# A two-layer cross-attention kernel with mixture of experts: stage borders without a block of their own, an identity turned on TensorE in pauses, and softmax reciprocals that travel over DRAM

## Chip, cores and metric

One core of a Trainium2 chip runs the whole program. The metric is the device time of one execution in microseconds (us), as the median of several runs.

## Reference

Eight batches of 100 rows of 256 numbers pass through two cross-attention layers, a small feed-forward layer between them, and a mixture of experts at the end. Keys and values of both attentions come from one context of 1444 positions of 128 numbers per batch; there are 16 heads of 128.

```python
x = x + _L0_xattn_ref(_layernorm(x), ctx, mask, Wq, Wk, Wv, Wo)   # 8 key/value heads, masked softmax
x = x + _L0_ffn_ref(_layernorm(x), weight, rram_variation)        # x_q @ (ternary weight + variation)
x = x + _L1_xattn_ref(_layernorm(x), ctx, Wq, Wk, Wv, Wo, gq, gk) # 16 heads, q and k normed (rms)
x = x + _L1_ffn_ref(_layernorm(x), gate, ...)                     # 64 experts, 6 per row, 2 shared
```

Every attention is the same sum: scores = q.k / sqrt(128), softmax over the 1444 positions, times the values, times Wo.

## The kernel before

**Stages.** The program is a sequence of blocks, one a stage, and all engines meet between two blocks. Layer 0: weights are combined (0 to 34 us of the span), queries are made (34 to 77), attention runs (77 to 710). Then a stage called the seam (715 to 1008; names that begin with s_) makes the norms of layer 1's keys, the feed-forward layer and layer 1's combined weights. Layer 1: queries (1008 to 1101), attention (1101 to 1753; the router of the experts runs inside it), experts (1753 to 2094; names with ex_).

**Attention.** The combined weights let scores be taken straight from the context: q (already times Wk, 128 long) against the context. A batch has 1600 columns (head, query), cut into 13 tiles of 128. Step u of a batch computes the scores of tile u in three chunks (L690 to L692, three products each since every operand is split into a high and a low part), their running maximum on DVE (L861), the exponentials on ACT one step later (L1011), their transposes on PE (L710, against an identity), and the split of the turned exponentials into l_e_hi (ACT, L1019) and l_e_lo (DVE, L883). The product with the context (L737 to L742) runs once for each of four groups of columns (tiles 0-2, 3-5, 6-8, 9-12) into one PSUM tile, l_O, in the three steps from the one that is three after the group's last tile. `take_o` (DVE, L910) empties l_O three steps after that and multiplies by the reciprocals of the softmax's sums; until it has, the next group's product may not begin. Projections (L752) follow.

**The reciprocals** are made on DVE one column per tile (128 partitions x 3 or 4; L891, L893, L897 in layer 0 only) two steps after the group's last tile. `take_o` needs them along the free dimension and on all partitions (l_rden_b). In this kernel DVE splits them (CAST L900, difference L902), PE spreads them by products with the identity (`spread_rden`, L721 and L723: two for each tile, 416 in all, ahead of the group's first product with the context), and ACT copies the result from PSUM (`take_rden`, L1027).

**DMA queues.** SP issues nearly everything on queue q1: for the next batch the context (l_ctxT_raw, L325, and l_ctxN_raw), the mask, and the queries in four groups (l_q_raw, L620). ACT turns each group of them into l_q_hi (L987) in its program order, between its exponentials. At the start of layer 0's attention SP first loads 2 MB for the seam (`following.load`: kn_W, kn_raw, ffn_wt, ffn_r). `following.clear` writes zeros over token_rows in DRAM, eight pieces of 1 MB a batch, behind the batch's loads on the same queue. POOL's own queue q0 carries layer 1's rows of key norms (l_side<-r_rows, L339).

**Borders.** The seam's SP stores its key norms (r_rows<-s_rT, L1460) and waits for the last of them; `end_layer` is a block of its own after layer 0 in which POOL clears semaphores. In the queries stages x_hi (ACT, L486) and x_lo (DVE, L529) are made whole before PE begins. POOL's last scatters of layer 1's attention (L1333) carry token copies for the experts.

Of the kernel before, what the change touches and what calls it, by code (L numbers as in the profile page):

```python
# [14 lines left out]
NB = 8  # L15
Q = 100
# [37 lines left out]
class Core:  # L54
# [9 lines left out]

    def begin_stage(self):

        self.outer, self.layer, self.sems = (self.layer, self.sems), ExitStack(), []
# [288 lines left out]
def queries_phase(k, tag, rms, xnT, A_hi, A_lo, ahead, qd, ctxT_in, ctxN_in, mask_in, r_in, Wq, ident, sc_d,  # L356
                  sc_rows):
# [7 lines left out]
    if rms:  # L365
# [3 lines left out]
            sem(n) for n in ("sc_turned", "sc_taken", "sc_stored", "sc_moved", "sc_zero"))  # L369
    kept = ahead.kept  # L370
    n_back, full = NB * TILES_B, TILES_B - 1
    with ExitStack() as k.phase:
# [12 lines left out]
        with nc.Block() as block:  # L385
            @block.gpsimd
            def _(pool):
                pool.memset(ahead.ctxN_raw[:, KB - 1, :], 0.0).then_inc(padded, 1)
                if rms:
                    for tile in range(BUFS):  # L390
                        ahead.load_r(pool, r_in, 0, tile)

            @block.sync
            def _(sp):
# [24 lines left out]
                if rms:  # L419
                    sp.wait_ge(sc_moved, 16 * TILES_B)  # L420

            @block.tensor
            def _(pe):
# [46 lines left out]
            def _(act):  # L470
# [15 lines left out]
                act.activation(x_hi[:], xnT[:].rearrange("p c b q -> p c (b q)"), ACT.Copy).then_inc(xhi_s, 1)  # L486
# [24 lines left out]
            def _(dve):  # L511
# [16 lines left out]
                dve.wait_ge(xhi_s, 1)  # L528
                dve.tensor_tensor(x_lo[:], xnT[:].rearrange("p c b q -> p c (b q)"), x_hi[:],  # L529
                                  ALU.subtract).then_inc(xlo_s, 1)  # L530
# [37 lines left out]
def attention_phase(k, tag, rms, X, xnT, ident, identR, part, ahead, qd, Bw, sc_rows, ctxT_in, ctxN_in, mask_in, r_in,  # L568
                    following, routing, load_shared, spent):
# [15 lines left out]
    rden_split, spread, rden_in, sc_s = sem("rden_split"), sem("spread"), sem("rden_in"), sem("sc_now")  # L585
# [3 lines left out]
    with ExitStack() as k.phase:  # L589
# [10 lines left out]
        den, rden = sb("den", [128, TILES_B, 3]), sb("rden", [128, TILES_B])  # L600
        rden_hi, rden_lo = sb("rden_hi", [128, TILES_B], F32R), sb("rden_lo", [128, TILES_B], F32R)
# [10 lines left out]
        with nc.Block() as block:  # L612
            @block.sync
            def _(sp):
# [6 lines left out]

                if following:
# [6 lines left out]
                for nb in range(1, NB):  # L629
# [7 lines left out]
                    load_q(b, nb, 1)  # L637
                    sp.wait_ge(ctxN_split, 3 * (b + 1))
                    ahead.load_N(sp, ctxN_in[nb])
                    load_q(b, nb, 2)  # L640
                    load_q(b, nb, 3)
                    if following:
                        following.clear(sp, b, NB - 1)
                if load_shared:
                    sp.wait_ge(ctxT_split, 3 * NB)
                    sp.wait_ge(ctxN_split, 3 * NB)
                    load_shared(sp)
                if following:
                    following.wait(sp)
                sp.wait_ge(ctxT_loaded, 16 * NB)  # L650
# [7 lines left out]
            def _(pool):  # L658
                pool.memset(den[:], 1.0).then_inc(zeroed, 1)
                if following:  # L660
                    following.zeros(pool)
                if routing:
# [3 lines left out]
                if rms:  # L666
                    for n in range(BUFS, NB * TILES_B + 10):
# [3 lines left out]
                        if routing:  # L671
                            for rb, copies in routing.steps_at(routing.POOL_AT, n):
                                for i in copies:
                                    routing.scatter(pool, rb, i)

            @block.tensor
            def _(pe):
# [16 lines left out]
                def turn(b, i):  # L694
# [5 lines left out]
                    if c == 0:  # L700
                        for g in range(4):
                            if t == (GROUP_LAST[g] + PRODUCT - 2) % TILES_B and (b > 0 or g < 3):
                                pe.wait_ge(rden_in, 4 * (b if g < 3 else b - 1) + g + 1)
# [9 lines left out]

                def spread_rden(b, g):

                    pe.wait_ge(rden_split, 4 * b + g + 1)
                    pe.wait_ge(elo_s, SLOTS_B * b + 3 * GROUP_LAST[g] + 1)
                    for i in range(len(COLS[g])):
                        rows, kk = min(128, GROUP_W[g] - 128 * i), GROUP_LO[g] // 128 + i
                        out = T_ps[0][:, 128 * i:128 * i + rows]  # L720
                        pe.matmul(out, rden_hi[0:rows, kk:kk + 1].to_broadcast([rows, 128]), identR[0:rows, 0:rows],  # L721
                                  start=True, stop=False)
                        ins = pe.matmul(out, rden_lo[0:rows, kk:kk + 1].to_broadcast([rows, 128]), identR[0:rows, 0:rows],  # L723
                                        start=False, stop=True)
                    ins.then_inc(spread, 1)
# [41 lines left out]
                def rest(b, u):  # L767
                    for g in range(4):
                        i = u - (GROUP_LAST[g] + PRODUCT)
                        if i == 0:  # L770
                            spread_rden(b, g)
# [38 lines left out]
            def _(dve):  # L810
# [76 lines left out]
                def reciprocals(b, g):  # L887
# [3 lines left out]
                    dve.tensor_reduce(rden[:, ks], den[:, ks, :], AX_X, ALU.add).then_inc(rden_s, 1)  # L891
                    dve.wait_ge(rden_s, RD * (4 * b + g) + 1)
                    dve.reciprocal(rden[:, ks], rden[:, ks]).then_inc(rden_s, 1)  # L893
                    if not rms:
                        dve.wait_ge(side_made, 4 * (b + 1))
                        dve.wait_ge(rden_s, RD * (4 * b + g) + 2)
                        dve.tensor_scalar(rden[:, ks], rden[:, ks], seen[:, b % 2:b % 2 + 1], None, ALU.mult)\  # L897
# [1375 lines left out]
```

## Time and profile before

| | us |
|---|---|
| median of 3 runs | 2099.21 (2098.1 to 2100.48) |
| the profiled execution's own time | 2095.86 |
| its span | 2094.1 |
| PE busy in the span | 1977.0 (94%) |
| DVE busy | 1525.0 (73%) |
| ACT busy | 1309.4 (63%) |
| POOL busy | 473.3 (23%) |

All rows below are from the profiled execution. Times are counted from the start of its span. The granted TensorE clock is given as a share of full speed: 1.00 is 2.4 GHz, 0.50 is 1.2 GHz.

### The profile page before, as it was taken

Reading aid. Unit: us, or ns where it says so; the run is one execution under the profiler, and the core shown is the slowest. Engines: PE = TensorE matmul, PEld = TensorE weight load, DVE = VectorE, ACT = ScalarE, POOL = GpSimd, SP = SyncE. Lnnn points to the kernel's source line nnn. Section 1 sums busy time; section 2 is a strip of 40 time slices with the busy share of each in tenths; the row PEclk is TensorE's granted clock in tenths of the full one; section 3 lists DMA queues with packets and bytes.
Section 4 is the critical chain, followed back from the end, with each engine's and each line's share of the span. In section 5 each row is a group of like instructions: output and inputs, shape, how many; then the busy total and the mean of one; then the engine's idle time right before and its main releaser. Section 6 shows DMA issues by size and latency. Waiting matters only on the chain. (4 is left out here: it accounts for less than half of the span.)

```text
span 2094.1 us, 36268 instructions
## 1 busy us (share of the span) xinstructions
PE 1977.0 (94%) x10882; PEld 1691.5 (81%) x10882; DVE 1525.0 (73%) x4585; ACT 1309.4 (63%) x3164; POOL 473.3 (23%) x767
## 2 busy tenths in 40 slices
PE   6899999999999899999698999999999998999992
PEld 5899899899889677888577988888898895677762
DVE  4587887887887498877547888888888874555555
ACT  3676776777777487888347777777777772222220
POOL 0000000000000277776102113223223222233331
PEclk9999999999999999999899999999999998999996
DMA  4454144144230310010417455465465331899995
GB/s 170 170 210 184 45 191 184 54 182 184 66 151 1 122 52 23 24 57 4 137 49 197 142 160 155 141 169 154 143 163 163 114 105 44 256 317 324 309 291 177
DMA packets 131635, 302.89 MB, mean 145 GB/s; under 512 B 19466, under 2 KB 77194, under 8 KB 122634
## 3 DMA queue, kind: packets, MB, share of 16 engines
q1 hardware_dynamic: 105626, 208.67, 30.1%
q0 software_dynamic: 25840, 92.15, 15.6%
q8 instruction: 83, 1.36, 0.3%
q14 instruction: 86, 0.70, 0.1%
HBM read 208.77 MB, written 91.97 MB: 144 GB/s over the span
## 5 line engine op out<-in xcount | busy, mean ns | idle before, releaser
L883 DVE TENSOR_TENSOR l_e_lo<-l_T,l_e_hi 128x512 fp32r<-128x512 f32 (+3 forms) x624 | 369.2, 619 | 207.9 <-ACT l_e_hi L1019 207.7
L1019 ACT ACTIVATE l_e_hi<-l_T 128x512 fp32r<-128x512 f32 (+1 forms) x624 | 317.5, 582 | 301.5 <-PE l_T L710 301.4
L710 PE MATMUL l_T<-ident,l_E 128*128 128x128 f32 (+1 forms) x2496 | 300.3, 269 | 6.1 <-DVE l_e_lo L883 5.5
L1011 ACT ACTIVATE l_E<-l_E,l_negm 128x512 f32<-128x512 f32 (+1 forms) x416 | 298.2, 729 | 10.7 <-DVE l_negm L867 10.6
L710 PEld LDWEIGHTS l_T<-ident,l_E 128*128 128x128 f32 (+1 forms) x2496 | 274.0, 140 | 23.0 <-issue 12.8
L690 PE MATMUL l_S<-l_ctxT_hi,l_q_hi 128*128 128x512 f32 (+3 forms) x624 | 267.8, 429 | 7.2 <-DVE l_mx L861 4.5
L737 PE MATMUL l_O<-l_e_hi,l_ctxN_hi 128*128 128x384 f32 (+1 forms) x704 | 249.9, 355 | 2.1 <-DVE xnT L910 1.3
L739 PE MATMUL l_O<-l_e_hi,l_ctxN_lo 128*128 128x384 f32 (+1 forms) x704 | 242.7, 345 | 0.0
L738 PE MATMUL l_O<-l_e_lo,l_ctxN_hi 128*128 128x384 f32 (+1 forms) x704 | 242.2, 344 | 0.0
L1611 ACT ACTIVATE s_sq<-s_ps 128x512 f32<-128x512 f32 (+1 forms) x364 | 215.5, 598 | 41.6 <-PE s_ps L1524 16.4
L691 PE MATMUL l_S<-l_ctxT_lo,l_q_hi 128*128 128x512 f32 (+3 forms) x624 | 237.8, 381 | 0.0
L692 PE MATMUL l_S<-l_ctxT_hi,l_q_lo 128*128 128x512 f32 (+3 forms) x624 | 237.8, 381 | 0.0
L1683 DVE TENSOR_REDUCE s_ss<-s_sq 128x4 f32<-128x512 f32 (+2 forms) x364 | 185.1, 543 | 47.5 <-POOL s_sq L1498 46.4
L339 POOL DMA_DIRECT2D l_side<-r_rows x224 | 119.3, 539 | 433.8 <-DVE l_mx L861 424.6
L1522 PE MATMUL s_ps<-s_Wh,s_ch 128*128 128x512 f32 (+1 forms) x364 | 149.2, 410 | 9.1 <-DVE s_Wl L1674 7.0
L861 DVE CUSTOM_DVE_ANT_0 l_E<-l_S,l_side,l_sc_now 128x512 f32<-128x512 f32 (+1 forms) x208 | 150.7, 740 | 2.5 <-issue 1.6
L1488 POOL CAST s_ch<-kn_raw 128x128 fp32r<-128x128 f32 x8 | 3.2, 399 | 640.4 <-POOLq L77 636.0
L690 PEld LDWEIGHTS l_S<-l_ctxT_hi,l_q_hi 128*128 128x128 f32 (+1 forms) x624 | 115.4, 185 | 35.1 <-DVE l_mx L861 5.2
L1524 PE MATMUL s_ps<-s_Wh,s_cl 128*128 128x512 f32 (+1 forms) x364 | 143.5, 394 | 0.0
L1523 PE MATMUL s_ps<-s_Wl,s_ch 128*128 128x512 f32 (+1 forms) x364 | 143.2, 393 | 0.0
L2081 DVE COPY ex_hidT<-ex_hid_ps 96x256 f32<-96x256 f32 (+1 forms) x117 | 48.3, 413 | 129.1 <-PE ex_hid_ps L1956 129.1
L1892 POOL DMA_INDIRECT result_rows<-ex_y,ex_to x101 | 97.8, 968 | 187.4 <-ACT ex_y L2026 185.5
(298 smaller groups left out, 4200.4 us busy)
## 6 DMA issues: line engine op xcount, KB each, us to landing
token_rows<-zero SPq DMA_DIRECT2D x56, 1024.0 KB
ex_wgu<-in_wgu SPq DMA_DIRECT2D x101, 352.0 KB, 5.1
ex_wd<-in_wd SPq DMA_DIRECT2D x101, 192.0 KB, 6.8
l_side<-r_rows POOLq DMA_DIRECT2D x32, 564.1 KB, 4.3
ex_rows<-token_rows SPq DMA_DIRECT2D x101, 128.5 KB
l_ctxT_raw<-in_ctxT SPq DMA_DIRECT2D x16, 722.0 KB, 6.8
l_ctxN_raw<-in_ctxN SPq DMA_DIRECT2D x16, 704.0 KB
l_q_raw<-q_rows SPq DMA_DIRECT2D x42, 192.0 KB, 3.9
```

Source lines behind the costliest of these rows:

```text
L690: pe.matmul(out, qh, ctxT_hi[:, lo:lo + w], start=True, stop=False)
L691: pe.matmul(out, qh, ctxT_lo[:, lo:lo + w], start=False, stop=False)
L692: pe.matmul(out, ql, ctxT_hi[:, lo:lo + w], start=False, stop=True).then_inc(scores_ready, 1)
L710: ins = pe.transpose(T_ps[c][0:w, 128 * j:128 * j + rows], E[0:rows, buffer_of(b, t), lo:lo + w], ident[0:rows, 0:rows])
L737: pe.matmul(out, ctxN_hi[:, j, :], e_hi[:, j, lo:lo + w], start=(j == 0), stop=False)
L738: pe.matmul(out, ctxN_hi[:, j, :], e_lo[:, j, lo:lo + w], start=False, stop=False)
L739: ins = pe.matmul(out, ctxN_lo[:, j, :], e_hi[:, j, lo:lo + w], start=False, stop=False)
L883: dve.tensor_tensor(e_lo[:, TB * c:TB * c + n, at:at + rows], T_ps[c][:, 0:128 * n].rearrange("p (j q) -> p j q", j=n)[:, :, 0:rows], e_hi ...
L1011: act.activation(E[0:rows, buffer_of(b, t), lo:lo + w], said, ACT.Exp, bias=negm[0:rows, t:t + 1], accum_out=den[0:rows, kk, c:c + 1]).the ...
L1019: act.activation(e_hi[:, TB * c:TB * (c + 1), at:at + rows], T_ps[c][:, :].rearrange("p (j q) -> p j q", j=TB)[:, :, 0:rows], ACT.Copy).th ...
L1611: act.activation(sq[0:n, M * (i % 2) + m, :], ps[0:n, m, :], ACT.Square).then_inc(sq_s, 1)
L1683: dve.tensor_reduce(ss[0:n, i, HG * m:HG * (m + 1)], sq[0:n, M * (i % 2) + m, :].rearrange("p (h d) -> p h d", h=HG) [:, :, 0:HD if m < 2 ...
```

## The change

- `spread_rden`, `take_rden` and the split of the reciprocals are gone. DVE turns the reciprocals in blocks of 32x32; SP writes them to a small DRAM tensor (four writes of 3 or 4 rows of 128 bytes), waits for them, and reads them back to all partitions (192 or 224 KB). `take_o` waits for that read.
- `following.clear` moves from SP's queue to POOL's, and from the middle of a batch to its first scores.
- The block of `end_layer` is gone; its semaphores are cleared later by POOL. The last 11 stores of key norms move from the seam's SP to POOL in layer 1's queries. The scatters of one batch's tokens move from layer 1's attention to the experts stage.
- x_hi and x_lo are made in halves; PE's first 16 query products (of 32) wait for the first half alone.
- `keep_turning`: PE turns the identity 10 times at the seam's start, 18 times after its last chunk, 6 at its end, 9 at the start of layer 1's queries, and 9 and 6 in the last steps of either attention. Nothing reads the results.

```diff
@@ end_layer
-        with self.nc.Block() as block:
-            @block.gpsimd
-            def _(pool):
-                for s in self.sems:
-                    pool.sem_clear(s)
-        self.layer.close()
+        spent = self.layer, self.sems
         self.layer, self.sems = ExitStack(), []
+        return spent
+def keep_turning(pe, out, ident, n):
+    for _ in range(n):
+        pe.transpose(out, ident[:], ident[:])
@@ queries_phase
+                    for n in (GROUPS_K - 2, GROUPS_K - 1):
+                        store_r(pool, r_in.rearrange("(h b) k -> h (b k)", h=H), rT, n, r_stored)
+                for s in spent:
+                    pool.sem_clear(s)
...
+                if rms:
+                    keep_turning(pe, ps[:, 3, 0:128], ident, 9)
                 pe.wait_ge(xlo_s, 1)
                 for n in range(H):
                     query(n)
+                pe.wait_ge(xlo_s, 2)
...
+                for half in range(2):
+                    xs = slice(HALF * Q * half, HALF * Q * (half + 1))
+                    dve.wait_ge(xhi_s, half + 1)
+                    dve.tensor_tensor(x_lo[:, :, xs], xnT[:].rearrange("p c b q -> p c (b q)")[:, :, xs], x_hi[:, :, xs],
+                                      ALU.subtract).then_inc(xlo_s, 1)
@@ attention_phase, SP
+                def spread(b, g):
+                    n, w, half = len(COLS[g]), GROUP_W[g], g % 2
+                    sp.wait_ge(rden_s, RD * (4 * b + g + 1))
+                    if b > 0 or g >= 2:
+                        sp.wait_ge(o_taken, 4 * b + g - 1)
+                    for i in range(4):
+                        sp.dma_start(rden_d[half].rearrange("(k i r) -> k i r", i=4, r=32)[0:n, i, :],
+                                     rden_T[32 * i:32 * i + n, :]).then_inc(rden_out, 16)
+                    sp.wait_ge(rden_out, 64 * (4 * b + g + 1))
+                    sp.dma_start(rden_b[:, half, 0:w], rden_d[half, 0:w].partition_broadcast(128)).then_inc(rden_in[half], 16)
...
                     load_q(b, nb, 0)
                     load_q(b, nb, 1)
+                    if b > 0:
+                        spread(b - 1, 3)
+                    load_q(b, nb, 2)
+                    spread(b, 0)
                     sp.wait_ge(ctxN_split, 3 * (b + 1))
                     ahead.load_N(sp, ctxN_in[nb])
-                    load_q(b, nb, 2)
                     load_q(b, nb, 3)
-                    if following:
-                        following.clear(sp, b, NB - 1)
+                    spread(b, 1)
+                    spread(b, 2)
+                spread(NB - 2, 3)
@@ attention_phase, POOL
                     following.zeros(pool)
+                    for b in range(NB - 1):
+                        pool.wait_ge(scores_taken, SLOTS_B * b + 1)
+                        following.clear(pool, b, NB - 1)
@@ attention_phase, PE
-                def spread_rden(b, g):
...
                     for u in range(TILES_B, TILES_B + 7):
                         route(TILES_B * (NB - 1) + u)
+                        if u == TILES_B + 1:
+                            pe.wait_ge(scores_taken, SLOTS_B * NB)
+                            keep_turning(pe, S_ps[0][:, 0:128], ident, 9)
                         rest(NB - 1, u)
                         projections(NB - 1, u)
+                    keep_turning(pe, S_ps[0][:, 0:128], ident, 6)
@@ attention_phase, DVE
-                    dve.tensor_copy(rden_hi[:, ks], rden[:, ks]).then_inc(rden_s, 1)
-                    dve.wait_ge(rden_s, RD * (4 * b + g + 1))
-                    dve.tensor_tensor(rden_lo[:, ks], rden[:, ks], rden_hi[:, ks], ALU.subtract).then_inc(rden_split, 1)
+                    if b > 0 or g > 0:
+                        dve.wait_ge(rden_out, 64 * (4 * b + g))
+                    dve.transpose(rden_T[:], rden_now[:]).then_inc(rden_s, 1)
...
-                    dve.wait_ge(rden_in, 4 * b + g + 1)
+                    dve.wait_ge(rden_in[g % 2], 16 * (2 * b + g // 2 + 1))
@@ seam_phase, PE
+                keep_turning(pe, r_ps[:, 0:128], ident, 10)
...
+                    if i == CH:
+                        pe.wait_ge(sq_s, M * CH)
+                        keep_turning(pe, ps[:, 0, 0:128], ident, 18)
...
+                keep_turning(pe, ps[:, 0, 0:128], ident, 6)
@@ experts, POOL
+                for i in range(TOPK):
+                    routing.scatter(pool, LAST - 1, i)
```

SP, first batch of layer 0's attention, before: the loads for the seam, the next batch's loads, and at the end the eight clears (token_rows<-zero).

```order
L1378 DMA ffn_r<-in_rramT 128x512
L325 DMA l_ctxT_raw<-in_ctxT 128x1444
L334 DMA l_mask_u<-in_mask 128x1444
L620 DMA l_q_raw<-q_rows 128x384 x2
L328 DMA l_ctxN_raw<-in_ctxN 128x11x128
L331 DMA l_ctxN_raw<-in_ctxN 36x128 x3
L620 DMA l_q_raw<-q_rows 128x384
L620 DMA l_q_raw<-q_rows 128x448
L1389 DMA token_rows<-zero 128x2048 x8
```

The same place in the changed kernel, where rden_rows is the DRAM tensor of the reciprocals:

```order
L1402 DMA ffn_r<-in_rramT 128x512
L331 DMA l_ctxT_raw<-in_ctxT 128x1444
L340 DMA l_mask_u<-in_mask 128x1444
L640 DMA l_q_raw<-q_rows 128x384 x3
L649 DMA rden_rows<-l_rden_T 3x32 x4
L652 DMA l_rden_b<-rden_rows 128x384
L334 DMA l_ctxN_raw<-in_ctxN 128x11x128
L337 DMA l_ctxN_raw<-in_ctxN 36x128 x3
L640 DMA l_q_raw<-q_rows 128x448
L649 DMA rden_rows<-l_rden_T 3x32 x4
```

The third group of queries now stands ahead of the context rows, the reciprocals' writes and reads stand between the loads, and the clears are gone from this queue. On POOL the changed kernel has them at the start of the same stage, the first eight behind the first taken scores alone:

```order
L699 MEMSET l_den 128x39
L1405 MEMSET zero 128x2048
L1413 DMA token_rows<-zero 128x2048 [waits next_zeroed,l0_scores_taken]
L1413 DMA token_rows<-zero 128x2048 x7
L1413 DMA token_rows<-zero 128x2048 [waits l0_scores_taken]
L1413 DMA token_rows<-zero 128x2048 x7
```

Before, POOL issued no DMA in this stage; a pair of these rows is one batch.

PE between the scores of a step and the second group's product with the context, before:

```order
L690 MATMUL l_S<-l_ctxT_hi,l_q_hi 128x420
L691 MATMUL l_S<-l_ctxT_lo,l_q_hi 128x420
L692 MATMUL l_S<-l_ctxT_hi,l_q_lo 128x420
L721 MATMUL l_T<-identR,l_rden_hi 128x128
L723 MATMUL l_T<-identR,l_rden_lo 128x128
L737 MATMUL l_O<-l_e_hi,l_ctxN_hi 128x384
```

In the changed kernel the L721 and L723 rows are absent, and the product follows the scores. At the end of layer 0's attention PE has turns that were not there:

```order
L769 MATMUL l_O<-l_e_lo,l_ctxN_lo 128x448
L779 MATMUL l_Y<-l_B,xnT 100x256 x5
L107 MATMUL l_S<-ident 128x128 x6
L632 UNCONDITIONAL_BRANCH
L1538 UNCONDITIONAL_BRANCH
L107 MATMUL s_rps<-ident 128x128 x10
L1549 MATMUL s_ps<-s_Wh,s_ch 128x512
```

The 6 and the 10 turns of the identity stand on either side of the border (the two branches), ahead of the seam's first product.

## Rows read from the trace of the kernel before

**Rows 1.** Windows: us; busy (count) of PE, PEld, DVE, ACT, POOL; PEclk; DMA share; GB/s.

```profile
100.00:700.00 600.00, 596.84 (x3606) 541.60 (x3607) 481.70 (x1400) 428.31 (x1111) 0.00 (x0) 1.00 0.34 127
...
716.60:722.70 6.10, 6.10 (x15) 4.75 (x16) 3.64 (x5) 3.07 (x6) 3.30 (x8) 0.50 1.01 351
...
1011.60:1016.30 4.70, 4.66 (x14) 4.61 (x15) 1.22 (x4) 0.29 (x1) 0.48 (x1) 0.50 1.06 286
...
1733.00:1740.00 7.00, 7.00 (x23) 5.98 (x23) 0.39 (x2) 0.54 (x1) 0.00 (x0) 0.51 0.00 0
```

**Rows 2.** Line L721: count, duration ns min/median/max, first and last start.

```profile
L721 PE MATMUL l_T<-identR,l_rden_hi x208: 218/274/419, 100.3 to 1733.9; 128*128 128x128 f32 x96, 64*128 64x64 f32 x8
```

**Rows 3.** Timeline of DVE and PE around a second group's spread: start, us, engine, line.

```profile
194.54 0.55 DVE L910 TENSOR_TENSOR xnT<-l_O,l_rden_b 128x384 f32<-128x384 f32 x1
...
194.62 0.23 PE L721 MATMUL l_T<-identR,l_rden_hi 128*128 128x128 f32 x1
...
195.24 0.40 PE L737 MATMUL l_O<-l_e_hi,l_ctxN_hi 128*128 128x384 f32 x1
```

**Rows 4.** Timeline of DVE and PE around a fourth group's spread, and its take_o.

```profile
234.17 0.16 DVE L902 TENSOR_TENSOR l_rden_lo<-l_rden,l_rden_hi 128x4 fp32r<-128x4 f32 x1
...
234.81 0.30 PE L721 MATMUL l_T<-identR,l_rden_hi 128*128 128x128 f32 x1 [0.18 <-DVE l_e_lo L883]
...
235.93 0.47 PE L737 MATMUL l_O<-l_e_hi,l_ctxN_hi 128*128 128x448 f32 x1
...
253.74 0.61 DVE L910 TENSOR_TENSOR xnT<-l_O,l_rden_b 128x448 f32<-128x448 f32 x1
```

**Rows 5.** Loads by SP and POOL: landing of the stores, and the issues with median us to landing.

```profile
DMA to landing us min/median/max: 1.3/1.4/2.8
...
l_side<-r_rows POOLq DMA_DIRECT2D x32, 564.1 KB, 4.3
...
l_q_raw<-q_rows SPq DMA_DIRECT2D x42, 192.0 KB, 3.9
```

**Rows 6.** Timeline of SP's queue and ACT at the start of layer 0's attention.

```profile
81.30 0.94 SPq L620 DMA_DIRECT2D l_q_raw<-q_rows  x2
...
90.05 0.52 ACT L987 ACTIVATE l_q_hi<-l_q_raw 128x384 fp32r<-128x384 f32 x1 [2.49 <-DMA l_q_raw<-q_rows]
```

**Rows 7.** Queues (packets, MB, share) at 1014 to 1019, 81 to 90 and 110 to 128.

```profile
q0 software_dynamic: 259, 1.01, 83.0%
q1 hardware_dynamic: 218, 0.11, 11.8%
...
q1 hardware_dynamic: 1088, 2.89, 82.4%
...
q1 hardware_dynamic: 1053, 7.52, 101.6%
```

**Rows 8.** Timelines at three borders: last work of a stage, first of the next.

```profile
33.68 0.38 ACT L220 ACTIVATE l_B<-l0c_ps 128x256 f32<-128x256 f32 x1
...
709.64 0.42 DVE L915 TENSOR_TENSOR X<-X,l_Y 100x256 f32<-100x256 f32 x1 [2.50 <-PE l_Y L752]
...
714.80 0.82 SPq L1453 DMA_DIRECT2D s_raw<-in_ctxT  x2
...
1002.25 0.27 ACT L1624 ACTIVATE s_rT<-s_rps 48x128 f32<-48x128 f32 x1 [0.51 <-PE s_rps L1531]
...
1008.17 0.35 SPq L325 DMA_DIRECT2D l_ctxT_raw<-in_ctxT  x1
...
1749.85 0.23 DVE L1273 TENSOR_SCALAR l_m_weight<-l_m_weight,l_m_col 100x6 f32<-100x6 f32 x1
1752.91 0.33 SPq L1906 DMA_DIRECT2D ex_wgu<-in_wgu  x1
```

**Rows 9.** The split of x at the start of layer 0's queries.

```profile
34.35 1.54 ACT L486 ACTIVATE l0q_xhi<-xnT 128x1600 fp32r<-128x1600 f32 x1 [0.29 <-PEq L174]
...
35.92 1.82 DVE L529 TENSOR_TENSOR l0q_xlo<-xnT,l0q_xhi 128x1600 fp32r<-128x1600 f32 x1 [7.78 <-ACT l0q_xhi L486]
```

More of the change, by code:

```diff
@@ L584, in attention_phase @@
         sem(n) for n in ("pv_thirds", "o_taken", "y_ready", "y_added", "rden"))
-    rden_split, spread, rden_in, sc_s = sem("rden_split"), sem("spread"), sem("rden_in"), sem("sc_now")
+    rden_out, rden_in, sc_s = sem("rden_out"), [sem(f"rden_in{i}") for i in range(2)], sem("sc_now")
     zeroed = sem("zeroed")
@@ L647, in _ @@
                     load_shared(sp)
+                for g in range(4):
+                    spread(NB - 1, g)
                 if following:
                     following.wait(sp)
+                for i in range(2):
+                    sp.wait_ge(rden_in[i], 32 * NB)
                 sp.wait_ge(ctxT_loaded, 16 * NB)
@@ L672, in _ @@
                             for rb, copies in routing.steps_at(routing.POOL_AT, n):
[L673 to L674 removed]
+                                if rb < NB - 2:
+                                    for i in copies:
+                                        routing.scatter(pool, rb, i)
             @block.tensor
@@ L712, in turn @@
                     ins.then_inc(turned, 1)
-                def spread_rden(b, g):
[L716 to L725, printed above, removed]
                 def context_product(b, g, j):
@@ L1021, in e_high @@
                                    ACT.Copy).then_inc(ehi_s, 1)
-                def take_rden(b, g):
-                    act.wait_ge(spread, 4 * b + g + 1)
-                    if b > 0 or g >= 2:
-                        act.wait_ge(o_taken, 4 * b + g - 1)
-                    act.activation(rden_b[:, g % 2, 0:GROUP_W[g]], T_ps[0][:, 0:GROUP_W[g]], ACT.Copy).then_inc(rden_in, 1)
                 def route(turn):
@@ L1381, in zeros, with clear @@
         pool.memset(self.zero[:], 0.0).then_inc(self.zeroed, 1)
-    def clear(self, sp, part, parts):
+    def clear(self, pool, part, parts):
         if part == 0:
-            sp.wait_ge(self.zeroed, 1)
+            pool.wait_ge(self.zeroed, 1)
         for i in range(self.pieces * part // parts, self.pieces * (part + 1) // parts):
             lo, hi = self.WIDTH * i, min(self.WIDTH * (i + 1), self.rows.shape[1])
-            sp.dma_start(self.rows[:, lo:hi], self.zero[:, 0:hi - lo]).then_inc(self.cleared, 16)
+            pool.dma_start(self.rows[:, lo:hi], self.zero[:, 0:hi - lo]).then_inc(self.cleared, 16)
     def wait(self, sp):
@@ L1393, in wait, with store_r, seam_phase @@
         sp.wait_ge(self.cleared, 16 * self.pieces)
-def seam_phase(k, X, xnT, ident, ready, A_hi, A_lo, Bw, weights, Wq, Wq_in, ctxT_in, r_out):
+def store_r(engine, r_out, rT, n, stored):
+    for i in range(GK * n, min(GK * (n + 1), CH)):
+        j, w = i - GK * n, keys_of(i)
+        engine.dma_start(r_out[:, 128 * i:128 * i + w], rT[H * j:H * (j + 1), n % 2, 0:w]).then_inc(stored, 16)
+def seam_phase(k, X, xnT, ident, ready, A_hi, A_lo, Bw, weights, Wq, Wq_in, ctxT_in, r_out, rT):
     nc = k.nc
@@ L1473, in _ @@
                             sp.dma_start(Wq[:, c, :], Wq_in[:, c, :]).then_inc(wq_in, 16)
-                for n in range(BLOCKS_K - 4, GROUPS_K):
+                for n in range(BLOCKS_K - 4, GROUPS_K - 2):
                     store(n)
@@ L2136, in experts_phase, with attention_layer @@
     k.phase = k.whole
-def attention_layer(k, layer, X, xnT, ident, identR, part, a, scratch, following=None, ready=None, experts=None):
+def attention_layer(k, layer, X, xnT, ident, identR, part, a, scratch, following=None, ready=None, experts=None,
+                    first=None):
     nc = k.nc
     t, kv, rms = f"l{layer}", (H // 2, H)[layer], bool(layer)
-    qd, sc_d, r_rows = scratch
+    qd, sc_d, r_rows, rden_d = scratch
     sources = [a[f"{n}{layer}"] for n in ("WqT", "WkT", "WvT", "Wo")]
@@ L2215, in program @@
         sc_d = nc.dram_tensor("sc_rows", (NB, HB), F32).ap()
-        scratch = qd, sc_d, r_rows
+        rden_d = nc.dram_tensor("rden_rows", (2, 512), F32).ap()
+        scratch = qd, sc_d, r_rows, rden_d
         between = Next(k, ExitStack(), a, token_rows)
         attention_layer(k, 0, X, xnT, ident, identR, part, a, scratch, following=between)
-        k.end_layer()
-        attention_layer(k, 1, X, xnT, ident, identR, part, a, scratch, ready=between,
+        first = k.end_layer()
+        attention_layer(k, 1, X, xnT, ident, identR, part, a, scratch, ready=between, first=first,
                         experts=(token_rows, result_rows, out))
```

59 lines of the change are left out of this document (28 added, 31 removed).

## Prediction

> **What bounds the kernel now.** I read first the windows by stage, then the timelines of PE and DVE around the places the change touches, then the DMA queues where a transfer is moved. In the middle of layer 0's attention PE is busy 596.84 of 600 us at full clock [rows 1]: attention takes 60% of the time and PE has next to no pauses there. But a busy PE is not always a PE that sets the pace: where a product waits for a tile to be emptied, PE time taken away ahead of it comes back as a wait. The borders are the other place: PE idles there for 5 to 9 us, and afterwards runs 6.10, 4.66 and 7.00 us at a granted clock of about 0.50 [rows 1]. The last 150 us of the experts are bound by the weights' stream and are not touched.
>
> **The spread on PE goes.** 416 products leave (208 rows of L721, as many of L723) [rows 2]. They issue every 0.10 us: six between 194.62 and 195.24 [rows 3]; so 416 x 0.11 = 46 us of PE at most. Not all of it comes back. In [rows 3] the first product with the context starts at 195.24, and `take_o` of the group before, which it must await, ends at 194.54 + 0.55 = 195.09. Without the spread PE would wait until 195.1: 0.15 us gained of 0.62. The first three groups of a batch are all so placed, each having a `take_o` in its own step. I take 0.17 for each of 3 x 16 = 48: 8 us. The fourth group (two steps behind the take_o before it) is not pinned: its spread runs from 234.81 to 235.93 [rows 4], 1.12 us, and it had waited 0.18 for DVE's l_e_lo, which the split of the reciprocals (L902, 0.16, and a cast of like length) had pushed back; a 32x32 transpose comes in, which no row shows; I take 0.2, bounds 0.1 and 0.7 (the 1.54 us of a 128x1600 pass [rows 9] scaled to a few hundred columns). So 1.25 for each of the 14 in steady running: 17.5. The first two groups of a layer and its drain, with no take_o before them, give about 4 more. Together **-30**. Bounds: -18 (16 fourth groups at 1.12) and -46.
>
> **The way over DRAM.** Per group: DVE's transpose, four writes, a wait, a read of 192 KB. From rows: four issues by SP of some 0.45 (81.30 has two in 0.94 [rows 6]) are 1.9, landing of a store 1.4, the next issue 0.5, landing of a query load of the same size 3.9 [rows 5]: 7.7 us. The cover: the fourth group's reciprocals were split at 234.33 and wanted by `take_o` at 253.74 [rows 4], 19.4 us later. So nothing, with 11 us to spare; with the slowest store (2.8) and a clear's packet beside each of the read's some 3 us more, still nothing. In the drain of the last batch the steps are shorter: 0.5, bounds 0 and 3 for both layers. SP waits inside each trip, with only the loads of the next batch behind it, which are wanted steps later.
>
> **The clears move to POOL's queue.** This is the costly part. At the start of layer 0's attention q1 carries 2 MB for the seam, the context, the mask and only then the queries of the next batch, issued at 81.30 and turned by ACT at 90.05 after a wait of 2.49 us [rows 6]: this is on the path already. Before, nothing ran beside it. Now eight clears of 1 MB, in packets of 8 KB, go on q0 as soon as the first scores are taken, about 81. Where both queues have work the trace shows 259 packets of q0 beside 218 of q1 [rows 7], about one for one, though q0's are far larger. From 81 to 90 q1 moves 1088 packets, 2.89 MB [rows 7]; the last 128 (0.19 MB) are the second query load's. So 960 packets, 2.7 MB, go ahead of the first, and with as many of 8 KB (7.9 MB) beside them 10.6 MB at 7.52 MB in 18 us, 418 GB/s [rows 7], take 25.3 us: landing near 106 in place of 90. ACT stands in order at that copy, and behind it every exponential, DVE and PE. **+16**, bounds 0 (clears late) and 20 (all 8.4 MB first); and PE's longer pause costs 1 us more in clock. Later batches issue those loads at the end of the batch before, and the clears start behind them: 0.
>
> **Borders.** Layer 0's attention ends at 710.06, the seam begins at 714.80 [rows 8]; between lies the block of `end_layer`. The shortest border shown is 0.29 (34.06 to 34.35 [rows 8, 9]); I take 1.0: **-3.7**. The seam's last work ends at 1002.52 and the next begins at 1008.17 [rows 8], with 11 stores of 0.4 us each and their landing in between; they move beside the queries: **-4.6**. Layer 1's attention ends on DVE at 1750.08, the experts begin at 1752.91 [rows 8], after POOL's scatters; six move to where POOL waits: **-1.8**. The split of x takes 1.54 and 1.82 [rows 9]; PE may begin after a half of each, 0.86 and 0.99 with some fixed part: -1.5 per layer, **-3.0**.
>
> **The clock.** PE's work of 6.10 us at 0.50 after the seam's start, of 4.66 at the start of layer 1's queries, and of 7.00 at 0.51 in layer 1's drain [rows 1] would take half at full clock: -3.0, -2.3, -3.4, together **-8.7**, if turning the identity counts as work for the clock. A batch is full of turns (L710) and the clock stays at 1.00 [rows 1], but products stand between them, so this is no proof. The turns themselves, 0.1 us each, stand in pauses; +0.4 where 9 overrun one. TensorE: Matmul & The Clock Gate in the Trainium skill (Part 4: PE-mode transpose) says that turns do not count as PE being busy; by that the 8.7 would not come. No run here shows turns alone.
>
> **Sum.** -30 -3.7 -4.6 -1.8 -3.0 -8.7 = -51.8; +16 +1 +0.5 +0.4 = +17.9; net -33.9. The profiled execution took 2095.86, so 2062; it lies 3.4 us under the median of the runs, 2099.21. From the median: **2065**.
>
> **Rivals.**
> - *The turns don't keep the clock.* The 8.7 are lost: 2074. For it: no row shows turns alone holding 1.00. Against: in the drains the clock fell only after PE's longest pauses, and the turns fill those. By the sentence of the Trainium skill above this is the outcome.
> - *No stall at layer 0's start.* If the clears' packets come late, or give way to q1, the 17 are not paid: 2048. For it: POOL must write the descriptors of 1 MB at a time while DVE takes scores. Against: POOL's loads in layer 1, with DVE as busy, land in 4.3 us [rows 5]. SBUF — State Buffer in the Trainium skill (two separate sides) has DVE lock POOL out of writing descriptors in some of its modes; by that the clears would be late, and this the outcome.
> - *The spread's PE time comes back in full.* If DVE's chain to `take_o` moves forward as much as PE does (ACT loses a copy of 0.5 us a group, DVE two operations), attention gives 46: 2049 with the stall. Against: [rows 3].
> - *The way over DRAM is not hidden* (the other side). Each `take_o` then waits for the read, and PE's next product for it. It decides from a trip of 19.4 us on; to be slower than before it must cost 34 us in 64 groups, 0.53 each, so trips of 20 us: 2105 at 20.1. For it: in layer 0 the clears, in layer 1 POOL's rows share the engines. Against: 7.7 us from rows, and the slowest landing in [rows 5] adds 1.4.
> - *The change does nothing here:* the borders' time is not the block's or the stores', and PE's time comes back as waits: about 2095 to 2103.
>
> **Chances.** My forecast (alone 2056 to 2072) 0.40; no clock 0.20; no stall 0.15; full PE time 0.13; DRAM not hidden 0.07; nothing 0.05. Range 2040 to 2084: under it lie no stall and full PE time together, above it the last two. A difference under 0.2% (4 us) can't be told from none in this kernel. Faster 0.90, same 0.04, slower 0.06.
>
> **What would show it.** ACT's copy into l_q_hi near 106, with a DMA wait of 15 us or more, and both queues one for one from 81 on. The fourth group's product right behind l_e_lo; the others right behind `take_o`, with a short PE idle in place of the spread. `take_o` never released by a DMA but perhaps in the drain. Borders of 1 us at the seam's start and end; clock 1.00 in PE's first 6 us of the seam, in its first 5 of layer 1's queries and in the last drain. I am wrong if take_o waits for l_rden_b in steady steps, or if ACT turns the queries at 90.

## The result and the profile after

The changed kernel takes 2069.45 us (median of 4 runs, 2065.57 to 2072.9); beside it the kernel before took 2098.77. The ratio is 0.985, 95% interval 0.9832 to 0.9867, so 28 to 35 us are gained where 34 were forecast. The first lines of the page of its profiled execution, to be held against the table of before:

```profile
span 2063.8 us, 35834 instructions
...
PE 1936.5 (94%) x10539; PEld 1642.8 (80%) x10539; DVE 1517.3 (74%) x4525; ACT 1283.5 (62%) x3102; POOL 509.3 (25%) x835
```

PE is TensorE, PEld its weight loads, DVE VectorE, ACT ScalarE, POOL GpSimd; SP (SyncE) only issues transfers, and a q behind an engine's name is its sequencer. The span of this one execution is 30.3 us shorter than that of the execution profiled before.

The gain is a sum of unlike parts. The two timelines give the lengths below. Queries, attention and experts begin at their first computing instruction; a batch of an attention is counted from its first running maximum on DVE to that of the next batch (about 1 us behind the stage's start), and the seam from ACT's first instruction to ACT's last.

| stretch | before, us | after, us | change |
|---|---|---|---|
| layer 0 queries, with the border behind | 42.60 | 39.85 | -2.75 |
| layer 0 attention: first batch | 71.20 | 83.80 | +12.60 |
| its six steady batches, together | 466.63 | 457.32 | -9.31 |
| its last batch and drain | 94.36 | 91.31 | -3.05 |
| border to the seam | 4.94 | 0.43 | -4.51 |
| seam | 287.43 | 284.83 | -2.60 |
| border to layer 1's queries | 5.67 | 0.62 | -5.05 |
| layer 1 queries, with the border behind | 93.02 | 94.09 | +1.07 |
| layer 1 attention: first batch | 68.68 | 67.17 | -1.51 |
| its six steady batches, together | 475.57 | 463.06 | -12.51 |
| its last batch and drain | 103.47 | 102.14 | -1.33 |
| border to the experts | 3.00 | 0.45 | -2.55 |
| experts | 341.18 | 342.46 | +1.28 |

Three rows go the wrong way or move too little: the first batch of layer 0, layer 1's queries, and layer 1's last batch. (The experts' +1.28 is less than what that stage differs by between the profiles below, 342.0 to 347.3.) In the timelines of SP, DVE and PE around one fourth group of layer 0 the way over DRAM is seen whole (L934 is the new transpose on DVE, L649 the four writes, L652 the read, L764 the first product with the context, L942 `take_o`):

```profile
242.14 0.21 DVE L934 STREAM_TRANSPOSE l_rden_T<-l_rden_now 128x32 f32<-128x32 f32 x1
...
242.44 0.35 PE L736 MATMUL l_S<-l_ctxT_hi,l_q_lo 128*128 128x420 f32 x1
242.81 0.44 PE L764 MATMUL l_O<-l_e_hi,l_ctxN_hi 128*128 128x448 f32 x1
...
242.38 4.31 SPq L649 DMA_DIRECT2D rden_rows<-l_rden_T  x4
251.60 0.34 SPq L652 DMA_DIRECT2D l_rden_b<-rden_rows  x1
...
260.45 0.61 DVE L942 TENSOR_TENSOR xnT<-l_O,l_rden_b 128x448 f32<-128x448 f32 x1
```

And the landing of that one read, from the view of its line:

```profile
DMA to landing us min/median/max: 8.3/8.3/8.3
```

The product starts 0.37 us after the last scores; before, its spread and the wait ahead of it lay between [rows 4]. But the trip is far longer than 7.7 us: the writes are issued at 242.38, the read only at 251.60, and it lands 8.3 later, at 259.9 — 0.5 us before `take_o`. In a second group of the changed kernel PE now shows the idle time that the forecast put there, waiting for `take_o`:

```profile
202.84 0.55 DVE L942 TENSOR_TENSOR xnT<-l_O,l_rden_b 128x384 f32<-128x384 f32 x1
...
202.73 0.35 PE L736 MATMUL l_S<-l_ctxT_hi,l_q_lo 128*128 128x420 f32 x1
203.44 0.44 PE L764 MATMUL l_O<-l_e_hi,l_ctxN_hi 128*128 128x384 f32 x1 [0.36 <-DVE xnT L942]
```

**The start of layer 0's attention.** From POOL's and ACT's timelines:

```profile
76.64 4.44 POOL L1413 DMA_DIRECT2D token_rows<-zero  x8 [0.67 <-DVE l_mx L890]
...
100.84 0.52 ACT L1020 ACTIVATE l_q_hi<-l_q_raw 128x384 fp32r<-128x384 f32 x1 [16.12 <-DMA l_q_raw<-q_rows]
```

The queues' packets, MB and share between 82 and 100.8 us:

```profile
q0 software_dynamic: 822, 6.08, 76.6%
q1 hardware_dynamic: 837, 1.83, 24.9%
```

822 packets of one queue (q0, the clears) beside 837 of the other: one for one, though q0's carried 6.08 MB and q1's 1.83. ACT's wait grew from 2.49 [rows 6] to 16.12.

**The last batch of layer 1.** SP, DVE, PE and ACT; L2231 and L2232 load the shared experts' weights:

```profile
1650.14 0.36 SPq L2231 DMA_DIRECT2D l_ctxT_raw<-in_wgu  x1
...
1657.19 1.20 SPq L649 DMA_DIRECT2D rden_rows<-l_rden_T  x4
1663.09 0.34 SPq L652 DMA_DIRECT2D l_rden_b<-rden_rows  x1
...
1667.73 0.56 DVE L942 TENSOR_TENSOR xnT<-l_O,l_rden_b 128x384 f32<-128x384 f32 x1 [2.36 <-issue]
...
1668.35 0.69 PE L764 MATMUL l_O<-l_e_hi,l_ctxN_hi 128*128 128x384 f32 x1 [3.12 <-DVE xnT L942]
...
1673.45 0.60 ACT L1052 ACTIVATE l_e_hi<-l_T 128x512 fp32r<-128x512 f32 x1 [5.67 <-PE l_T L750]
```

The reciprocals were ready at 1644.55, but SP came to their writes only at 1657.19. It stood in two waits ahead of them, seen in the waits of its queue: until 1650.1 for DVE's last split of the context (L682; the weights are loaded into the tiles that it reads), and then for the weights themselves to land.

```profile
SPq L682 <- DVE l_ctxN_lo L858: 17.1, 1, 17.1
...
SPq L649 <- DMA l_ctxN_raw<-in_wd: 5.2, 1, 5.2
```

The read landed with `take_o` already waiting, and its idle time is put down to "issue": the releaser there is a DMA that the view doesn't name.

**Layer 1's queries.** Two rows of the waits of that stage:

```profile
DVE l1q_st L540 <- DMA q_rows<-l1q_st: 6.9, 1, 6.9
...
PE l1q_ps L445 <- DVE l1q_st L540: 6.1, 1, 6.1
```

PE starts earlier there, at 995.38, 1.95 us after the stage's first work (before: 3.45), and then stands 6.1 us behind a store of queries: DVE may not refill l1q_st until that store has landed. DVE's wait for the store was there before, but short:

```profile
DVE l1q_st L522 <- DMA q_rows<-l1q_st: 2.3, 1, 2.3
```

The windows of the changed kernel show what follows, and the clock at the borders:

```profile
705.00:708.00 3.00, 2.65 (x16) 1.95 (x14) 0.42 (x1) 0.02 (x1) 0.02 (x1) 1.00 0.00 0
708.00:714.00 6.00, 5.77 (x29) 4.54 (x30) 4.17 (x6) 5.17 (x9) 5.59 (x12) 1.00 0.77 232
...
993.40:1000.00 6.60, 5.79 (x34) 5.58 (x35) 4.19 (x9) 2.49 (x5) 6.29 (x13) 1.00 0.85 262
...
1012.10:1018.90 6.80, 3.96 (x11) 3.53 (x12) 3.54 (x8) 1.38 (x4) 0.00 (x0) 0.50 0.41 140
```

The clock is 1.00 at the seam's start and at the queries' start, where it was 0.50 [rows 1]; it falls to 0.50 behind the new pause instead.

### The profile page after: what moved, and what is told of

The parts are those of the page before. It is cut to its first block and busy times, and to the rows that moved or that the text cites. A ratio compares the mean times of both kernels' runs of the same rounds, so it can differ in the third digit from the quotient of the medians.

```text
span 2063.8 us, 35834 instructions
## 1 busy us (share of the span) xinstructions
PE 1936.5 (94%) x10539; PEld 1642.8 (80%) x10539; DVE 1517.3 (74%) x4525; ACT 1283.5 (62%) x3102; POOL 509.3 (25%) x835
## 5 line engine op out<-in xcount | busy, mean ns | idle before, releaser
L764 PE MATMUL l_O<-l_e_hi,l_ctxN_hi 128*128 128x384 f32 (+1 forms) x704 | 250.5, 356 | 22.9 <-DVE xnT L942 20.1
L764 PEld LDWEIGHTS l_O<-l_e_hi,l_ctxN_hi 128*128 128x128 f32 x704 | 132.7, 188 | 46.4 <-DVE xnT L942 35.5
```

The lines of the kernel that those rows point to most:

```text
L764: pe.matmul(out, ctxN_hi[:, j, :], e_hi[:, j, lo:lo + w], start=(j == 0), stop=False)
```

## The experiments

Every kernel but `turns_150` (a single execution, with its profile) was timed by turns with the kernel before; ratios of different groups were taken on different chips. All ratios are to the kernel before. The changed kernel itself, run again beside the first three:

> The changed kernel itself, as the measure for the runs beside it. Both theories: 2065 to 2073 us; layer 0's first copy of queries on ACT after a DMA wait of about 16 us, the fourth groups' read of the reciprocals landing within 1 us of take_o in layer 0.

2071.4 us, ratio 0.9852 (0.9833 to 0.9871). Where clears run beside them, the reads of layer 0's fourth groups landed 8.2 to 9.1 us after their issue and `take_o` came 9.0 to 9.6 after it. In one batch the read landed last: `take_o` stood idle 0.12 us and began 0.1 us after the landing. That batch took 76.40 us; the other five 76.2 to 76.3.

**Clears one a step** (`clears_step`).

```diff
                     for b in range(NB - 1):
-                        pool.wait_ge(scores_taken, SLOTS_B * b + 1)
-                        following.clear(pool, b, NB - 1)
+                        following.clear(pool, b, NB - 1, lambda j: pool.wait_ge(scores_taken, SLOTS_B * b + 3 * (4 + j)))
```

> The clears of token_rows stay on POOL's queue, but one piece of 1 MB a step from a batch's fifth step on, in place of eight at its first. Theory (the clears' 8-KB packets go one for one with q1's and hold the first query load): the copy into l_q_hi of the first group comes 13 to 16 us after the start of the attention, as before the change, and the kernel is 11 to 13 us faster than the changed one, about 2057; the fourth groups' trip over DRAM in layer 0 falls from 18 us to under 9. Rival (the trip or POOL's queue itself makes the stall): the wait of 16 us stays, and the time within 2 us of the changed kernel.

2052.8 us, ratio 0.9783 (0.9766 to 0.98). Timelines of ACT and POOL:

```profile
85.67 0.52 ACT L1019 ACTIVATE l_q_hi<-l_q_raw 128x384 fp32r<-128x384 f32 x1 [2.40 <-DMA l_q_raw<-q_rows]
...
89.20 0.72 POOL L1414 DMA_DIRECT2D token_rows<-zero  x1 [14.68 <-DVE l_mx L889]
93.69 0.57 POOL L1414 DMA_DIRECT2D token_rows<-zero  x1 [3.78 <-DVE l_mx L889]
```

The landing of layer 0's 32 reads of reciprocals:

```profile
DMA to landing us min/median/max: 2.9/3.2/3.9
```

The stall is gone: the copy comes 13.0 us after the stage's start and the first batch falls from 83.89 to 70.09 us. From the fourth groups' first write to the read's issue it is 2.2 to 3.0 us where it was 8.4 to 9.2, and the reads land in 3.9 at most. Same clears, same queue: only when they meet the loads was changed. Steady batches stay at 76.2, so the long trips had cost next to nothing, if by a hair (0.1 us in one batch of `after_again`). By the ratios the kernel is some 14 us faster than the changed one, as the first batch is; the medians differ by 18.6, and what the profiled runs differ by beyond the first batch lies in stages that the edit does not touch.

**No turns** (`no_turns`): `keep_turning` returns at once.

> The changed kernel without any of the turns of the identity. Theory (turns keep the clock): granted clock 0.50 again in PE's first 5 to 6 us of the seam, in the first 5 of layer 1's queries and in layer 1's drain; 3.0 + 2.3 + 3.4 = 8.7 us are lost less some 3 that a later start of layer 1's queries gives back in its waits for stores, so 5 to 9 us slower than the changed kernel. Rival (the pauses became short enough by the borders alone, turns don't count as work): clock and time as with the turns, within 1 us.

2070.73 us, ratio 0.9863 (0.9848 to 0.9878) beside 0.9852: no difference that can be measured. Windows at the seam's start, at the start of layer 1's queries, and from layer 0's last batch to that attention's end:

```profile
709.00:716.00 7.00, 5.07 (x22) 3.92 (x23) 4.46 (x7) 5.70 (x10) 6.18 (x13) 1.00 0.80 244
...
992.40:1002.60 10.20, 6.80 (x20) 6.22 (x21) 4.73 (x13) 2.75 (x6) 7.65 (x16) 0.50 0.70 204
...
616.26:708.89 92.63, 89.20 (x511) 78.08 (x509) 62.19 (x184) 53.78 (x140) 0.00 (x0) 0.98 0.04 12
```

The last stretch in the first profile of the changed kernel:

```profile
616.24:707.46 91.22, 88.90 (x526) 78.57 (x524) 62.17 (x184) 53.71 (x140) 0.00 (x0) 1.00 0.05 12
```

PE's first product of the seam, in its timeline, and DVE's wait for the store in layer 1's queries:

```profile
710.93 0.47 PE L1548 MATMUL s_ps<-s_Wh,s_ch 128*128 128x512 f32 x1 [2.50 <-DVE s_Wl L1705]
```

```profile
DVE l1q_st L539 <- DMA q_rows<-l1q_st: 4.1, 1, 4.1
```

The expectation failed in its sum and split in its parts. At the seam's start the clock stays at 1.00 in this run without a turn, behind a pause of 2.50 us in place of 6.99, which is the shorter border's doing (`best_no_turns` below has a run in which it does not stay). At the queries' start it falls without the turns, as expected, and yet the stage is no longer (93.0 us, against 93.2 and 93.7 in the two profiles with turns), since the wait for the store falls from 6.9 to 4.1 us, about what the start loses. A part that the expectation leaves out shows in layer 0: without turns its last batch and drain take 92.63 us with a fall of the clock in them, with turns 91.22 at 1.00. In the seven profiles with this kernel's turns it is 91.2 to 91.3, in the three that have the way over DRAM but no turns (`dram_only` and `best_no_turns` below) 92.5 to 92.6. So the turns there give 1.4 us, too little to be told in the whole time.

**Shared weights behind the second trip** (`shared_later`).

```diff
                 spread(NB - 2, 3)
-                if load_shared:
-                    ...
                 for g in range(4):
+                    if g == 2 and load_shared:
+                        ...
                     spread(NB - 1, g)
```

> In layer 1's last batch the shared experts' weights are loaded behind the first two trips of the reciprocals in place of ahead of them. Theory (SP's wait for those weights makes the first trip of that batch 12.6 us late): that take_o no longer waits, the last batch takes 71.7 us between its first and last scores in place of 76.75, no clock dip there, 5 us faster than the changed kernel. Rival (the stall is from the rows of key norms on POOL's queue): the batch stays at 76 us.

2067.96 us, ratio 0.9837 (0.982 to 0.9855); the last batch takes 71.6 us from its first to its last running maximum. SP's rows there:

```profile
1651.53 1.19 SPq L649 DMA_DIRECT2D rden_rows<-l_rden_T  x4
1656.47 0.34 SPq L652 DMA_DIRECT2D l_rden_b<-rden_rows  x1
...
1676.26 0.39 SPq L2231 DMA_DIRECT2D l_ctxT_raw<-in_wgu  x1
```

The attention shortens by 6.5 us against `after_again`, the whole by 3.4 in the medians (3 by the ratios). In its profiled run layer 1's queries, which the edit does not touch, took 2.3 us longer than in `after_again`'s; why the whole gains less than the stage is not shown.

**Key-norm rows after the queries' stores** (`r_later`).

```diff
-                    for tile in range(BUFS):
-                        ahead.load_r(pool, r_in, 0, tile)
                     for n in (GROUPS_K - 2, GROUPS_K - 1):
                         store_r(...)
+                    pool.wait_ge(kept[1], 32)
+                    for tile in range(BUFS):
+                        ahead.load_r(pool, r_in, 0, tile)
```

> In layer 1's queries POOL stores the last key norms first and loads its six tiles of key-norm rows only when the fourth store of queries has landed. Theory (those 3 MB go one for one with the context's rows on q1, the first store of queries stands behind them, and DVE's wait of 6.9 us for it eats what the halves and the clock gave): the wait falls below 1.5 us, PE's pause of 6.1 us and the clock's fall behind it go, the stage takes 84 to 88 us in place of 93 to 94, the kernel is 6 to 9 us faster than the changed one. Rival (the stores are held by the context's rows alone): the wait stays over 4 us and the time within 2 us.

2058.15 us, ratio 0.9816 (0.9802 to 0.9829). Two rows of the stage's waits:

```profile
PE l1q_ps L446 <- DVE l1q_st L541: 0.6, 2, 0.3
DVE l1q_st L541 <- PE l1q_ps L448: 0.4, 1, 0.4
```

The windows of its first 26 us:

```profile
994.30:1012.00 17.70, 16.62 (x92) 16.07 (x93) 12.79 (x27) 7.22 (x16) 5.54 (x12) 1.00 0.56 184
1012.00:1020.00 8.00, 7.49 (x35) 5.45 (x34) 5.66 (x15) 3.06 (x10) 0.00 (x0) 1.00 0.31 116
```

DVE no longer waits for the store, PE's pause is 0.6 in place of 6.1, the clock stays at 1.00, and the stage takes 86.20 us where it took 93.19. The rival falls: it was the key-norm rows on POOL's queue that held the store.

**The way over DRAM alone** (`dram_only`): the kernel before with the first point of the change, the clears left on SP's queue.

> The kernel before with the reciprocals' way over DRAM alone; clears stay on SP's queue, behind the last load of queries and ahead of two of the trips; borders, halves and turns as before. Theory (the way gives 1.6 us a batch in layer 0, 2.1 in layer 1, and some 4 in starts and drains; the clears cost nothing where they were): copy into l_q_hi at 90, layer 0's batches 76.2 and layer 1's 77.4 as in the changed kernel, 25 to 31 us faster than before less 5 for the shared weights' wait: 2073 to 2080. Rival (PE's time was already covered, and the gain is the borders'): within 5 us of the kernel before. Second rival (trips queue behind 8 MB of clears on the same ring): the second group's take_o waits in every batch of layer 0 and the gain there is lost.

2071.38 us, ratio 0.987 (0.9855 to 0.9885): 24 to 30 us of the gain. The copy into l_q_hi stands as before the change:

```profile
91.50 0.52 ACT L994 ACTIVATE l_q_hi<-l_q_raw 128x384 fp32r<-128x384 f32 x1 [2.21 <-DMA l_q_raw<-q_rows]
```

Batches take 76.2 us in layer 0 (one took 76.60) and 77.2 to 77.4 in layer 1 (the first 76.3), and the last batch has the late trip (77.3 us between its first and last running maximum). The clears on SP's ring do hold a trip, that of the second group in each of the seven batches that have clears: 16 to 18 us from its first write to its landing. In the first batch its `take_o` waited for it,

```profile
135.53 0.56 DVE L916 TENSOR_TENSOR xnT<-l_O,l_rden_b 128x384 f32<-128x384 f32 x1 [0.40 <-DMA l_rden_b<-rden_rows]
```

and in no other, so the second rival is out, and by this run the clears could have stayed where they were. It shows one thing more: the way over DRAM alone gives nearly what the whole change gives (0.987 beside 0.985). What the borders and the rest gained, the stall at layer 0's start and the wait for the store took back.

**150 turns** (`turns_150`) in place of 6 at the end of layer 0's attention.

> 150 turns of the identity in place of 6 at the end of layer 0's attention, so that PE does nothing else for some 16 us. If turns count as work for the clock: it stays at 1.00 through them and the seam starts at 1.00; one turn each 0.107 us, 16 us in all. If they don't count: the granted clock falls to 0.50 while they run, their spacing doubles on the way, and the seam's first products run at 0.50.

Windows over the turns:

```profile
707.70:712.00 4.30, 4.30 (x42) 4.30 (x41) 0.00 (x0) 0.00 (x0) 0.00 (x0) 1.00 0.00 0
712.00:716.00 4.00, 4.00 (x39) 4.00 (x38) 0.00 (x0) 0.00 (x0) 0.00 (x0) 1.00 0.00 0
716.00:720.00 4.00, 4.00 (x39) 4.00 (x38) 0.00 (x0) 0.00 (x0) 0.00 (x0) 1.00 0.01 4
```

PE's timeline has them as one row:

```profile
707.06 16.54 PE L107 MATMUL l_S<-ident 128*128 128x128 f32 x150
```

For 16 us PE does nothing but turn the identity, one each 0.11 us, and the granted clock stays at 1.00, where at the same border of the kernel before a pause of 6.99 us had brought it to 0.50. So turns of this fp32 identity hold the clock as work does; whether they alone would raise it from 0.50 this run does not show. Its one execution took 2086.48 us. The rule of TensorE: Matmul & The Clock Gate in the Trainium skill (Part 4: PE-mode transpose) that a transpose does not count as PE being busy in the same way is not borne out by this run.

**All three mended** (`all_three`): the edits of `clears_step`, `shared_later` and `r_later` together.

> Clears one a step, shared weights behind the second trip, key-norm rows after the stores of queries, all on the changed kernel. Theory (three separate stalls of 13, 5 and 6 to 9 us, which add): 2071.4 - 18.6 - 5 - 7, about 2040, with the clock at 1.00 in layer 0's start and layer 1's queries. Rival (they hide one another or new waits come): 2047 or more.

2043.66 us, ratio 0.9749 (0.9735 to 0.9762), the fastest kernel here: by the ratios some 22 us under the changed one (0.9852), not far from the sum of its parts (14, 3 and 8).

**Turns and halves, tried again on that kernel** (`best_no_turns`, `best_no_halves`): there the store no longer hides what they give.

```diff
 def keep_turning(pe, out, ident, n):
+    return
```

> The kernel with all three stalls mended, without any turn of the identity. Theory (turns do keep the clock, and in the changed kernel layer 1's wait for stores hid what that gives at the queries' start): the clock falls at the start of layer 1's queries and in a drain, 2 to 5 us slower than with the turns. Rival (short borders alone keep the clock): within 1.5 us.

2047.08 us, ratio 0.976 (0.9744 to 0.9775). Layer 1's queries take 88.29 us in place of 86.17, and their first window shows why (`best_no_turns`, then `all_three` at the same place):

```profile
981.90:988.80 6.90, 4.62 (x14) 4.62 (x15) 3.09 (x6) 1.96 (x4) 5.55 (x12) 0.51 0.78 232
```

```profile
979.50:986.00 6.50, 5.65 (x33) 5.44 (x34) 4.10 (x8) 2.47 (x5) 5.55 (x12) 1.00 0.87 248
```

The medians differ by 3.4 us, the ratios by 2.3 with intervals that overlap; the stage's 2.1 us and the clock are plain. The seam's start, where `no_turns` had kept its clock, loses it in this run behind the same pause (PE's timeline, then the window), and the seam takes 1.1 us longer than in `all_three`:

```profile
697.19 0.47 PE L1550 MATMUL s_ps<-s_Wh,s_ch 128*128 128x512 f32 x1 [2.51 <-DVE s_Wl L1707]
```

```profile
698.60:702.00 3.40, 3.40 (x9) 2.66 (x9) 1.89 (x4) 1.72 (x4) 1.98 (x6) 0.50 0.91 298
```

So the short border alone kept the clock there in one profile of two; in all eight with turns it stayed at 1.00. At the queries' start the turns are no full cure: there it fell in all four profiles without them for 6.8 to 13.7 us, and in three of the eight with them for 3.4. The other edit undoes the halves (ACT's as DVE's, shown here):

```diff
-                for half in range(2):
-                    ...
+                dve.wait_ge(xhi_s, 1)
+                dve.tensor_tensor(x_lo[:], xnT[:].rearrange("p c b q -> p c (b q)"), x_hi[:], ALU.subtract).then_inc(xlo_s, 1)
```

> The kernel with all three stalls mended, x_hi and x_lo made whole again in both layers. Theory (a half of 1.54 + 1.82 us on PE's path per layer): 1.5 us longer in each of the two queries stages, 3 us in all. Rival (the stages end with the stores of queries, not with PE's start): 1 us or less.

2052.32 us, ratio 0.9779 (0.9762 to 0.9796). Layer 0's queries take 40.69 us in place of 39.28 (+1.4, with one fall of the clock of 3.4 us in either), layer 1's 89.31 in place of 86.17 (+3.1, of which not all need be the halves': the clock falls twice in that stage, at its start and at 1067.6, and why is not shown). The rest of the difference lies in stages that the edit does not touch (the experts alone 3.7 longer in that profile), so it is not its own.

## Why the prediction was right, and where its terms were off

**The size came out nearly right, 2065 for 2069, by errors that cancel, and in so far by luck.** The main term, the spread, was right in mechanism and size; several of the smaller ones were off. The parts:

- *The spread, -30: right.* Alone it gave 24 to 30 us, with some 5 lost in the late trip of layer 1's last batch. The fourth group gains 1.65 - 0.37 = 1.28 us from last scores to product (forecast 1.25), a second group 0.81 - 0.71 = 0.10 (forecast 0.17, and the idle 0.36 that replaces it). Six steady batches give 9.31 and 12.51, that is 1.55 and 2.09 each, against 1.25 + 3 x 0.17 = 1.76. PE's full 46 us did not come: three spreads of four were covered, and that rival is out.
- *The trip over DRAM, "7.7 us from rows ... with 11 us to spare": wrong in layer 0, and it cost next to nothing there.* Beside the clears it takes 16.8 to 17.9 us from the first write against 18.1 until `take_o` (the cover forecast was 19.4): the writes and the read each meet the other queue's 8-KB packets. I had added 3 us for that, where it was 12 (5.4 with the queues free). The rival on the other side was 0.1 to 1.2 us from beginning to cost, and in `after_again` it had begun, with 0.1 in one batch; with the clears spread out 12 us are free. (The rival's own price was a little low: trips 0.7 us over the cover in 64 groups come to 2110, not 2105.)
- *The drain, 0.5 with bounds 0 and 3: the step that failed.* I priced SP's wait as hidden because what stands behind it in the queue is wanted late. In layer 1's last batch SP itself waits, for DVE's last split of the context and then for the shared experts' weights, with the first trip behind: 5.2 us between that batch's first and last maximum (76.8 in `after_again`, 71.6 in `shared_later`).
- *The stall at layer 0's start, +16: right in kind, 13.8 in size* (83.89 against 70.09). The mechanism is the one forecast, one packet for one. The estimate let the clears start when the scores were taken; POOL issued at 76.64, 2.5 us into the stage, and their first packets ran at 82, so a part of q1's had gone alone by then. So the rival without a stall is out; why those packets ran 5.4 us behind the first issue is not shown. DMA: Bandwidth & Descriptors in the Trainium skill (Queues, rings and completion order) has each DMA engine take turns between queues packet by packet; 822 against 837 packets agree.
- *Borders, -3.7, -4.6, -1.8: a little more, -4.5, -5.1, -2.6,* since 0.4 to 0.6 us remain and not the 1.0 that I took.
- *The split in halves, -1.5 a layer: right in layer 0 (1.4 in `best_no_halves`), lost in layer 1.* There PE's earlier start only brought the store's wait forward: DVE's part in it was 2.3 us before, 4.1 in `no_turns`, 6.9 in the changed kernel and gone in `r_later`. The step that failed is "PE may begin after a half": it names what waits at the stage's start, not what ends last in it.
- *The clock, -8.7 "if turning the identity counts as work": it counts, but little of the sum came of it.* The seam's 2.6 stand in `no_turns` too, behind the shorter border, though not in `best_no_turns`; the queries' start was kept by the turns and given back in the store's wait, with a fall of the clock behind it at 1012; layer 1's drain falls to 0.50 in five of the eight profiles with turns, for 3.4 us each (6.8 before). In the changed kernel the turns are worth nothing that can be measured in the whole time (1.4 us in layer 0's drain by the profiles, which the forecast did not count); with the store mended, 2 to 3 us by ratios and medians, no clearer than their overlapping intervals.

## What to carry to other kernels

A transfer moved to another queue is not hidden by being off the first one's ring: in these traces both queues were served packet by packet, so the large packets on one delayed the small ones on the other by their own size. Ask of each moved DMA what else is in flight when it starts, and spread it over time before moving it. And a gain at a stage's start is only a gain if the stage's end, here a store, does not wait for something else.

## What the runs showed that was not expected

- 150 turns of an fp32 identity, with nothing else on PE for 16 us, hold the granted clock at 1.00.
- Behind a pause of 6.99 us at the seam's start the clock was at 0.50 for 10 us in all; behind one of 2.50 us it stayed at 1.00 in one run and fell for 3.4 us in another.
- A transfer of 2 KB to DRAM and 224 KB back takes 5.4 us from issue to landing when the queues are free (2.2 + 3.2) and 17 to 18 beside clears in 8-KB packets.
